# First stage of a convolution and sweep block: x convolved in quarter tiles, VectorE's statistics of z moved into the chain's waits

### Which function is being tuned?

```python
def first_block(x):                      # x: 8 x 64 x 128 x 128, float32
    h = group_norm(x, 32 groups)         # per image, two channels a group
    h = concat(haar_dwt(h))              # 4 bands, half the height and width
    h = gelu(batchnorm(conv1x1(h, w_c1, b_c1)))   # batch statistics
    o = dwconv3x3(h); o = layernorm_chw(o)
    o = conv1x1(gelu(conv1x1(o, pw1)), pw2)
    h = gelu(batchnorm(conv1x1(o + h, w_c2, b_c2)))
    return haar_idwt(h)
x = x + first_block(x)
x = x + sweeps(group_norm(x))            # four directional scans, 9-tap lines
```

### What was edited?

The 128x128 tap matrices are block diagonal, and each matmul with one of them is replaced by four with 64x64 quarters of TensorE: r is the image of the pair (its rows), m is one of two neighbouring chunks (its columns). The rows of two chunks come out in two banks, one for each image, and three such pairs of banks take turns. ScalarE now evicts four 64x512 pieces for two chunks. The bias is likewise made for both images in both column halves. The loads of the next pair still wait for the end of the convolution two pairs before. On VectorE the preparation of the Haar weights goes behind the first quarter of the first pair's statistics of x. The statistics of z are no longer taken eight at a time behind each pair: one, one and two of them (if the pair before has any left) go into the three waits of each chain, and all that are left come behind the last pair.

```diff
--- before.py
+++ after.py
@@ -118,9 +118,12 @@
 def stem(nc, sem, x, w_c1, w_pw1, w_pw2, w_c2, params, mats,
          z, z_stats, pw1q, parq, pw2, c2, par, mat, pcol, matrix, bank):
 
+
+
     QUART = 4
     QPIX = PIX // QUART
     XCH = PIX // CHUNK
+    DUOS = CHUNKS // 2
     with ExitStack() as ctx:
         def sb(name, shape, dt=F32):
             return ctx.enter_context(nc.sbuf_tensor(name, shape, dt))
@@ -136,7 +139,7 @@
         dev = sb("dev", [P, 2])
         gmean = sb("gmean", [P, 2])
         rstd = sb("rstd", [P, 2])
-        zbias = sb("zbias", [P, 2])
+        zbias = sb("zbias", [P, 2, 2])
         epst = sb("epst", [P, 1])
 
         consts_in = sem("consts_in")
@@ -185,7 +188,7 @@
             for i in range(1, PAIRS // 2):
                 for q in range(2):
 
-                    sp.wait_ge(conv_done, ((i - 1) * 2 + q + 1) * CHUNKS)
+                    sp.wait_ge(conv_done, ((i - 1) * 2 + q + 1) * DUOS)
                     load(i, q)
             sp.wait_ge(mid_in, 16 * (2 * 8 + 2))
 
@@ -193,37 +196,46 @@
         def _(dve):
             nc.vector.memset(epst[:, :], EPS).then_inc(eps_set, 1)
 
-            dve.wait_ge(consts_in, 48)
-            ll, lh, hl, hh = (c1[:, n, :] for n in range(BANDS))
-            nc.vector.tensor_tensor(mix[:, 0, :], ll, lh, ALU.add)
-            nc.vector.tensor_tensor(mix[:, 1, :], ll, lh, ALU.subtract)
-            nc.vector.tensor_tensor(mix[:, 2, :], hl, hh, ALU.add)
-            nc.vector.tensor_tensor(mix[:, 3, :], hl, hh, ALU.subtract).then_inc(haar_step, 1)
-            dve.wait_ge(haar_step, 1)
-            nc.vector.tensor_scalar(mix[:, :, :], mix[:, :, :], 0.5, None, ALU.mult).then_inc(haar_step, 1)
-            dve.wait_ge(haar_step, 2)
-            for dy in range(2):
-                nc.vector.tensor_tensor(haar[:, 2 * dy, :], mix[:, dy, :], mix[:, 2 + dy, :], ALU.add)
-                last = nc.vector.tensor_tensor(haar[:, 2 * dy + 1, :], mix[:, dy, :], mix[:, 2 + dy, :],
-                                               ALU.subtract)
-            last.then_inc(haar_step, 1)
-
-            def z_statistics(i, q):
-                for k in range(CHUNKS):
-                    dve.wait_ge(z_done, (i * 2 + q) * CHUNKS + k + 1)
-                    nc.vector.bn_stats(z_stats[:, bass.ds((i * 2 + q) * CHUNKS + k, 1), :],
-                                       z[:, bass.ds(i * 2 + q, 1), k * CHUNK:(k + 1) * CHUNK])
-
-            def pair(i, q):
-                n = i * 2 + q
+            def prepare():
+                dve.wait_ge(consts_in, 48)
+                ll, lh, hl, hh = (c1[:, n, :] for n in range(BANDS))
+                nc.vector.tensor_tensor(mix[:, 0, :], ll, lh, ALU.add)
+                nc.vector.tensor_tensor(mix[:, 1, :], ll, lh, ALU.subtract)
+                nc.vector.tensor_tensor(mix[:, 2, :], hl, hh, ALU.add)
+                nc.vector.tensor_tensor(mix[:, 3, :], hl, hh, ALU.subtract).then_inc(haar_step, 1)
+                dve.wait_ge(haar_step, 1)
+                nc.vector.tensor_scalar(mix[:, :, :], mix[:, :, :], 0.5, None, ALU.mult).then_inc(haar_step, 1)
+                dve.wait_ge(haar_step, 2)
+                for dy in range(2):
+                    nc.vector.tensor_tensor(haar[:, 2 * dy, :], mix[:, dy, :], mix[:, 2 + dy, :], ALU.add)
+                    last = nc.vector.tensor_tensor(haar[:, 2 * dy + 1, :], mix[:, dy, :], mix[:, 2 + dy, :],
+                                                   ALU.subtract)
+                last.then_inc(haar_step, 1)
+
+
+            held = [n * CHUNKS + k for n in range(PAIRS) for k in range(CHUNKS)]
+
+            def z_statistics(before, count):
+                for _ in range(count):
+                    if held and held[0] // CHUNKS < before:
+                        v = held.pop(0)
+                        dve.wait_ge(z_done, (v + 1) * 2)
+                        nc.vector.bn_stats(z_stats[:, v:v + 1, :],
+                                           z[:, v // CHUNKS, v % CHUNKS * CHUNK:(v % CHUNKS + 1) * CHUNK])
+
+            def pair(n):
+                q = n % 2
                 for k in range(XCH):
+                    if n == 0 and k == XCH // QUART:
+                        prepare()
                     if k % (XCH // QUART) == 0:
-                        dve.wait_ge(x_in[q][k // (XCH // QUART)], 16 * (i + 1))
+                        dve.wait_ge(x_in[q][k // (XCH // QUART)], 16 * (n // 2 + 1))
                     last = nc.vector.bn_stats(x_stats[:, k, :], xb[:, q, k * CHUNK:(k + 1) * CHUNK])
                 last.then_inc(dve_step, 1)
                 dve.wait_ge(dve_step, n * LINKS + 1)
                 nc.vector.bn_aggr(mv[:, :], x_stats[:, :, :]).then_inc(mv_ready, 1)
 
+                z_statistics(n, 1)
                 dve.wait_ge(dev_done, n + 1)
                 nc.vector.tensor_copy(gmean[:, q:q + 1], bank[7][:, 0:1])
                 nc.vector.tensor_tensor(dev[:, 0:1], mv[:, 0:1], bank[7][:, 0:1], ALU.subtract)\
@@ -238,19 +251,24 @@
                 nc.vector.tensor_scalar(scaled[:, q, :, :], haar[:, :, :], rstd[:, 1:2], None, ALU.mult)\
                     .then_inc(scaled_ready, 1)
 
+                z_statistics(n, 2)
                 dve.wait_ge(bias_done, n + 1)
-                nc.vector.tensor_tensor(zbias[:, q:q + 1], pcol(P_BC1), bank[7][:, 2:3], ALU.subtract)\
-                    .then_inc(zbias_ready, 1)
+                for r in range(2):
+                    last = nc.vector.tensor_tensor(zbias[:, q, r:r + 1], pcol(P_BC1), bank[6 + r][:, 2:3],
+                                                   ALU.subtract)
+                last.then_inc(zbias_ready, 1)
 
             for n in range(PAIRS):
-                pair(n // 2, n % 2)
-                if n >= 1:
-                    z_statistics((n - 1) // 2, (n - 1) % 2)
-            z_statistics((PAIRS - 1) // 2, (PAIRS - 1) % 2)
+                pair(n)
+            z_statistics(PAIRS, PAIRS * CHUNKS)
 
         @block.tensor
         def _(pe):
             pe.wait_ge(consts_in, 48)
+
+            def weight(q, t, r):
+                return scaled[r * C:(r + 1) * C, q, t, r * C:(r + 1) * C]
+
             for n in range(PAIRS):
                 q = n % 2
                 pe.wait_ge(mv_ready, n + 1)
@@ -261,18 +279,25 @@
                     .then_inc(var_done, 1)
                 pe.wait_ge(scaled_ready, n + 1)
                 for t in range(TAPS):
-                    last = nc.tensor.matmul(bank[7][:, 2:3], scaled[:, q, t, :], gmean[:, q:q + 1],
-                                            start=(t == 0), stop=(t == TAPS - 1))
+                    for r in range(2):
+                        for m in range(2):
+                            last = nc.tensor.matmul(bank[6 + r][m * C:(m + 1) * C, 2:3], weight(q, t, r),
+                                                    gmean[r * C:(r + 1) * C, q:q + 1],
+                                                    start=(t == 0), stop=(t == TAPS - 1))
                 last.then_inc(bias_done, 1)
                 xv = xb[:, q, :].rearrange("p (i a j b) -> p a b i j", a=2, j=W2, b=2)
-                for k in range(CHUNKS):
-                    u = n * CHUNKS + k
-                    if u >= 4:
-                        pe.wait_ge(z_done, u - 3)
+                for d in range(DUOS):
+                    u = n * DUOS + d
+                    if u >= 3:
+                        pe.wait_ge(z_done, (u - 2) * 4)
                     for t in range(TAPS):
-                        last = nc.tensor.matmul(bank[u % 4][:, :], scaled[:, q, t, :],
-                                                xv[:, t // 2, t % 2, k * ROWS2:(k + 1) * ROWS2, :],
-                                                start=(t == 0), stop=(t == TAPS - 1))
+                        for r in range(2):
+                            for m in range(2):
+                                k = 2 * d + m
+                                last = nc.tensor.matmul(bank[u % 3 * 2 + r][m * C:(m + 1) * C, :], weight(q, t, r),
+                                                        xv[r * C:(r + 1) * C, t // 2, t % 2,
+                                                           k * ROWS2:(k + 1) * ROWS2, :],
+                                                        start=(t == 0), stop=(t == TAPS - 1))
                     last.then_inc(conv_done, 1)
 
         @block.scalar
@@ -284,11 +309,15 @@
                 nc.scalar.activation(rstd[:, 0:1], bank[7][:, 1:2], ACT.Sqrt, bias=epst[:, 0:1])\
                     .then_inc(std_ready, 1)
                 act.wait_ge(zbias_ready, n + 1)
-                for k in range(CHUNKS):
-                    u = n * CHUNKS + k
+                for d in range(DUOS):
+                    u = n * DUOS + d
                     act.wait_ge(conv_done, u + 1)
-                    nc.scalar.activation(z[:, n, k * CHUNK:(k + 1) * CHUNK], bank[u % 4][:, :], ACT.Identity,
-                                         bias=zbias[:, q:q + 1]).then_inc(z_done, 1)
```

(6 more changed lines are left out.)

### What does the profiler show before the change?

How to read it: one execution, slowest core, us unless ns; L and a number is a source line. 1 busy time by engine, 2 the same in 40 slices (tenths; PEclk the granted TensorE clock), 3 DMA queues, 4 the chain that set the end, 5 groups by cost and what they waited for, 6 DMA issues and landing times. The chain is left out here.

```text
span 3034.4 us, 63251 instructions
## 1 busy us (share of the span) xinstructions
PE 2769.5 (91%) x23794; PEld 2494.7 (82%) x23794; DVE 1696.5 (56%) x4907; ACT 633.2 (21%) x1429; POOL 314.0 (10%) x217
## 2 busy tenths in 40 slices
PE   5988975647999999999999996999999999999995
PEld 2454222217999999999999996999999999999995
DVE  6724777883444444466666664444444466666665
ACT  0142134546000555400000002300355500000000
POOL 0000037770000000000002220000000000002220
PEclk9998997878999999999999998999999999999998
DMA  6400029999900000000002998940000000000997
GB/s 263 194 20 2 1 78 268 258 255 266 93 0 0 0 0 0 0 0 0 0 0 28 123 111 172 189 42 0 0 0 0 0 0 0 0 0 0 103 126 102
DMA packets 898705, 204.39 MB, mean 67 GB/s; under 512 B 793568, under 2 KB 892000, under 8 KB 892384
## 3 DMA queue, kind: packets, MB, share of 16 engines
q1 hardware_dynamic: 898656, 203.73, 34.4%
HBM read 136.60 MB, written 67.11 MB: 67 GB/s over the span
## 5 line engine op out<-in xcount | busy, mean ns | idle before, releaser
L1030 PE MATMUL bank<-line,taps 128*128 128x128 f32 x20320 | 2273.5, 274 | 37.8 <-DVE line L1065 36.1
L1030 PEld LDWEIGHTS bank<-line,taps 128*128 128x128 f32 x20320 | 2272.7, 191 | 38.5 <-DVE line L1065 36.4
L1053 DVE SCALAR_TENSOR_TENSOR line<-bank,y 128x128 f32<-128x128 f32 x2032 | 675.7, 333 | 1060.4 <-PE bank L1030 1057.8
L1055 DVE SCALAR_TENSOR_TENSOR y<-bank,y 128x128 f32 (+1 forms) x1520 | 565.7, 372 | 0.0
L1010 ACT ACTIVATE y<-fresh 64x128 f32 (+1 forms) x1024 | 325.4, 318 | 708.8 <-DVE fresh L1055 702.8
L904 POOL TENSOR_TENSOR y<-y,res 128x1024 f32<-128x1024 f32 x48 | 113.7, 2413 | 2155.8 <-DVE y L1055 2050.7
L706 PE MATMUL bank<-z,c 128*128 128x512 f32 x256 | 149.5, 740 | 99.1 <-DVE x L832 96.3
L999 ACT ACTIVATE y<-y,gn_bias,gn_scale x128 | 93.7, 802 | 615.8 <-DMA y<-x_rows 613.6
L706 PEld LDWEIGHTS bank<-z,c 128*128 128x128 f32 x256 | 58.1, 239 | 189.7 <-DVE x L832 121.4
L1055 DVE SCALAR_TENSOR_TENSOR fresh<-bank,y 128x128 f32<-128x128 f32 x512 | 143.7, 281 | 0.0
L273 PE MATMUL bank<-xb,scaled 128*128 128x512 f32 x256 | 121.6, 636 | 0.0
(11 more groups left out here) (121 smaller groups left out, 574.2 us busy)
## 6 DMA issues: line engine op xcount, KB each, us to landing
xb<-in_x SPq DMA_DIRECT2D x16, 2048.0 KB, 17.0
xc<-in_x SPq DMA_DIRECT2D x32, 1024.0 KB, 9.9
x_rows<-x SPq DMA_DIRECT2D x64, 512.0 KB, 7.7
y<-x_rows SPq DMA_DIRECT2D x32, 1024.0 KB, 11.6
res<-x_rows SPq DMA_DIRECT2D x128, 256.0 KB, 6.4
out<-y SPq DMA_DIRECT2D x48, 512.0 KB, 10.9
out<-y SPq DMA_DIRECT2D x32, 160.0 KB, 3.9
out<-y SPq DMA_DIRECT2D x16, 128.0 KB, 2.7
```

The source lines that it names most:

```text
L1030: last = nc.tensor.matmul(sums(c, sweep, parity), taps[:, sweep * SHIFTS + d, :], line[:, c, :, d:d + W2], start=(d == 0), stop=(d == SHIF ...
L1053: nc.vector.scalar_tensor_tensor(out=inner(line, c), in0=sums(c, sweep, parity), scalar=0.0, in1=src, op0=ALU.max, op1=ALU.add).then_inc(l ...
L1055: nc.vector.scalar_tensor_tensor(out=dst, in0=sums(c, sweep, parity), scalar=0.0, in1=src, op0=ALU.max, op1=ALU.add).then_inc(y_ready[c], 1)
```

### How long did it take before?

| what | value |
|---|---|
| median of three runs | 3035.5 us (3033.86 to 3037.05) |
| the profiled execution | 3036.23 us, span 3034.4 us |
| granted TensorE clock, mean | 0.961 |
| first stage, first load issued to last statistics of z | 0.75 to 170.43 us |
| TensorE, convolution of x (L273), whole stage | 121.6 us busy, 256 instructions |
| VectorE, statistics of x (L222) and of z (L214) | 76.6 and 20.1 us busy |
| ScalarE, eviction to z (L290), 128x512 | 687 ns each, 32 of them |
| x loads: quarter of a pair (2048 KB), issue to landing | 7.1 / 17.0 / 39.5 us (min, median, max) |

### What did the forecast say?

TensorE's convolution bounds the first stage until 170.4 us, then VectorE at 25 us a pair; stage end near 133 gives 37 us less, minus 2 for clock or overlap: 35 us. Predicted 3000.5 us, 8 in 10 between 2994 and 3011.

### What happened to the run time?

The kernel now needs 1.5% less time.

The kernel takes 2991.51 us (median of 4, 2991.07 to 2992.74) against 3036.28 us (3033.86 to 3039.59) for the one before, run beside it: a ratio of 0.9852, 95% interval 0.9835 to 0.9870.

What follows compares the result with a forecast made beforehand.

Steps and rivals of the forecast that it cites:

- The mechanism in the first stage: First stage: TensorE's convolution, 30.4 us a pair, bounds it until 170.4 us; what the stage loses in length the kernel loses.
- The tiles run side by side: TensorE's convolution of x: four quarter tiles run at once, so a pair takes about 16 us in place of 30.4.
- The rival: TensorE's convolution: float32 instruction pairs or column halves do not overlap, 58 us a pair, kernel about 3145; slower given 0.04.
- VectorE becomes the pace: First stage: VectorE then sets the pace with statistics of x, aggregate and chain, together 25 us a pair.
- The first chain: VectorE, first pair: its chain ends near 37.5 us, 2 us earlier with the Haar weights moved.
- The 1.8 us of Haar weights: VectorE, first pair: preparing the Haar weights behind the first quarter ends the chain 2 us earlier.
- the later chains: VectorE: a 3.1 us chain, four statistics of z in its waits and 16 more bias instructions cost 4.5 to 5 us.
- The 20 us from there to the end of the stage: End of first stage: from the last chain near 113 us to evictions and last statistics near 133.
- the wait of 4.08 us named for each chain: First stage before the change: VectorE waits 4.08 us for TensorE before each chain.
- the first quarter of the third pair's x: Loads of x: VectorE gets this quarter at 62.6 us, 8.6 us after the issue, when its chain has just ended.
- this allowance: First stage: some 2 us off the 37 us gain should clock or tile overlap be worse in the short convolutions.
- The largest term: Behind the first stage: no change of length counted; the kernel loses just what the first stage loses.

### Why the prediction fell short of the gain

The mechanism in the first stage was right, and the gain was forecast 10 us too small: 35 us forecast, 44.8 measured (3036.28 to 2991.51 us), which is 2.5 us below the forecast range.

**The main cause.** The convolution of x on TensorE set the pace of the first stage, and its quarter tiles run four at a time: 512 instructions are busy 67.7 us where 256 were busy 121.6. With the quarter tiles alone the kernel took 3000.86 us (against 3034.91 before, ratio 0.9891, 0.9875 to 0.9908) and its first stage ended 30.7 us earlier. With VectorE's new order alone it took 3033.32 us (ratio 0.9997, 0.9987 to 1.0006). Put on top of the tiles, the same order ends the stage another 9.6 us earlier (130.42 against 140.04), since VectorE sets the pace by then: 1.8 us of Haar weights leave its path ahead of the first convolution, and 4.8 us of statistics of z leave it in each of two pairs, of which 3.7 and 4.7 us arrive at the convolutions; 0.5 us is lost again at the end. The shorter convolution also frees the buffers of x sooner (the loads of the third pair are issued at 52.23 us and not at 69.50). How much of the tiles' 30.7 us needs that was not separated.

**The tiles run side by side.** The prediction drew this from the 32x32 tiles of the next stage, 34 ns an instruction, and put the convolution of a pair at about 16 us; it took 16.5 to 17.4. The rival, that the two instructions of a float32 matmul or the two column halves exclude each other, would have made it 58 us and fell. The prediction called the matmuls four times as many, as the description of the change does, and half of each useful; they are twice as many, and each quarter holds weights throughout, as the prediction's own 128 instructions a pair say (64 before). The Trainium skill, page "TensorEngine Tiling (Array Packing)", section "Tiling Modes", has a 64x64 mode of four tiles, and says that different tiles can load weights and multiply in parallel. The trace agrees: the 64x64 instructions come at 132 ns each, where the 128x128 ones came at 475.

**VectorE becomes the pace.** This was forecast, with 25 us a pair; 24.0, 25.3 and 24.3 were measured. The first chain was forecast to end at 37.5 us and ended at 36.0; before the change it ended at 38.5. The 1.8 us of Haar weights were forecast as 2, so the forecast had added about a microsecond for the bias, as far as can be told; in the first chain the 32 bias instructions took 1.03 us where the 8 had taken 1.86. (The prediction counted 16 more; they are 24 more.) Of the later chains it expected 4.5 to 5 us with four statistics of z in the waits, and the last took 4.2. So over three pairs the error grew: 113 us was forecast for the last chain and 109.6 measured. The 20 us from there to the end of the stage were nearly right (20.5). Two readings were off without harm: the wait of 4.08 us named for each chain stood before the fourth, with 11.05 before the second and 4.47 before the third; and the first quarter of the third pair's x was expected at 62.6 us, but VectorE took it up without a wait at 60.0 and waited 0.83 us for the second quarter.

**The steps that were mis-sized.** The prediction found the stage to end at 133 us, 37 less than before, and then took 2 us off the gain in case the clock or the overlap should be worse. Its 17 us from the last chain to the end of the last convolution already held what the slow start costs (17.2 measured), so nothing more was lost there. The stage ended at 130.1 us. Of the 10 us missed, 3 are the chains, 2 this allowance, almost 1 the kernel before, which measured 3036.3 beside the new one and 3035.5 alone, and 4 lie behind the first stage.

**The largest term was put at nothing.** The prediction let everything behind the first stage stay as long as it was, and gave no reason. Between the two profiles it got 4.0 us shorter, 3.5 of them around the layer norm's constants (28.8 us against 25.4 for the same instructions): TensorE waits there between short matmuls, its granted clock falls to the lower level (1.2 GHz), and it was 0.50 on average over 26 us in the profile before and 0.62 after. Most of such a difference comes without any edit. The kernel before, run once more, had 0.67 there and took 3.3 us less behind the stage; the changed kernel with its statistics of z moved had 0.50 and took 3.7 us more than the changed kernel. So the runs show 40.3 us in the stage as the change's own. Whether the other 4 us belong to it is open. All five executions of the changed kernel lie within 1.7 us (2991.07 to 2992.74) and both of its profiles had 0.62, while the kernel before ranged from 3030.32 to 3039.59, so the changed kernel may meet the long low stretch less often. The interval allows either (a ratio of 0.9835 to 0.9870 is 39 to 50 us).

### What carries over to other kernels?

A block-diagonal weight is half zeros: cut into the quarters that hold something, with two chunks side by side in the columns, it takes little more than half the TensorE time (67.7 us for 121.6) at the price of twice the evictions, which pays as long as ScalarE has the room (43.8 us busy in a stage of 130). When a change moves the pace to another engine, the work that stands on the new engine's path between the release of one step and the next is worth nearly its full length (9.6 us of 11.4 here), while the same reordering ended the stage only 0.7 us earlier with the old tiles. Put such work behind the last step, where the other engines are still busy, rather than spend care on fitting it into short waits, which gained nothing here: with all 32 statistics behind the last pair the stage ended 0.4 to 0.85 us earlier.

### What did the runs show of the hardware?

- The clock's lower level after a wait of TensorE (4.5 us here) lasts differently long in executions of the same kernel. Two executions of the unaltered kernel before run the same 16 matmul instructions from 276.7 us on, one in 3.69 us and the other in 1.95, and differ by 3.3 us behind the first stage. The Trainium skill, page "TensorE: Matmul & The Clock Gate", section "The HAM clock gate (the "warmup" mystery)", says that the activity is watched in free-running windows, so that the same kernel meets a different number of slow matmuls at its start from run to run. The two executions of the kernel before show the like in its middle, while the two of the changed kernel came out alike (0.62 and 0.62). What decides it in a given execution is not shown.
- The same shows in the convolutions with the old tiles: 29.05 us for 64 instructions where the granted clock is 1.00 throughout, 30.66 where it falls once near the start (0.94 over the convolution).
- An activation of 512 columns on 64 partitions costs 681 to 687 ns, as much as one over all 128 (687 ns). Half of the 64 activations write to the other 64 partitions than they read from.
- 32 matmul instructions of 64x64 with one column take 1.03 us, as long as 8 of 128x128 (1.05 us).
